# The first x of an eight-block adapter, loaded in halves around the second quarter of W_down

## The diff under test

The x^T of blocks 0 and 1 comes in two gathers each, of 128 rows of 2 KB: chunks 0 to 3 ahead of the second quarter of W_down, chunks 4 to 7 behind it. TensorE waits for the second gather ahead of chunk 4, and ScalarE's sum of squares of block 1 waits for both and stands one place later. VectorE makes the row numbers of the halves in one more instruction, and splits the biases ahead of its register loads instead of behind them.

```diff
+            def load_part(s, part):
+
+                pool.indirect_dma_start(transposed(s)[:, part * (H // 2):(part + 1) * (H // 2)], None,
+                                        x.rearrange("r (q n) -> (r q) n", q=2),
+                                        bass.IndirectOffsetOnAxis(part_row_at[:, s, part:part + 1], 0)
+                                        ).then_inc((xT_loaded, rest_loaded)[part][s], DMA)
+
...
             load_w(0, 0)
-            pool.wait_ge(rows_indexed, 1)
-            load_half(0, X_T)
-            load_half(1, X_T)
+            pool.wait_ge(parts_indexed, 1)
+            load_part(0, 0)
+            load_part(1, 0)
             load_w(0, 1)
+            load_part(0, 1)
+            load_part(1, 1)
             pool.wait_ge(halves_indexed, 2)
             load_w(0, 2)
             load_half(2, X_T)
...
             def square_x(s):
                 act.wait_ge(xT_loaded[s], DMA)
+                if s < FLOATS:
+                    act.wait_ge(rest_loaded[s], DMA)
...
             square_w(0, 0, wsquares_ready)
+            square_w(0, 1, wsquares_ready)
             square_x(1)
-            square_w(0, 1, wsquares_ready)
             square_w(0, 2, wsquares_ready)
...
+                dve.wait_ge(rows_indexed, 1)
+                dve.scalar_tensor_tensor(out=part_row_at[:, :, :],
+                                         in0=half_row_at[:, 0:FLOATS, X_T:X_T + 1].broadcast_to([P, FLOATS, 2]), scalar=1,
+                                         in1=whole(EITHER, EITHER + 2).unsqueeze(1).broadcast_to([P, FLOATS, 2]),
+                                         op0=ALU.logical_shift_left, op1=ALU.bitwise_or).then_inc(parts_indexed, 1)
...
+            split_biases()
             load_registers(SECOND, THIRD)
-            split_biases()
...
                     if c == 0:
                         pe.wait_ge(xT_loaded[s], DMA)
+                    if c == HC // 2:
+                        pe.wait_ge(rest_loaded[s], DMA)
```

More of the change, by code:

```diff
@@ L87 @@
 LESS_SECOND, FIRST_ROW, ROLE_ROWS = LESS_FIRST + 1, LESS_FIRST + 2, LESS_FIRST + 2 + R
-CONSTS = ROLE_ROWS + R
+EITHER = ROLE_ROWS + R
+CONSTS = EITHER + 2
 def constants():
@@ L110, in constants @@
     c[:, FIRST_ROW:ROLE_ROWS] = p[:, None] == PARTS * np.arange(R)
-    c[:, ROLE_ROWS:CONSTS] = p[:, None] // PARTS == np.arange(R)
+    c[:, ROLE_ROWS:EITHER] = p[:, None] // PARTS == np.arange(R)
+    c[:, EITHER:CONSTS] = np.tile(np.arange(2, dtype=np.int32), (P, 1)).view(np.float32)
     return c
@@ L168, in adapter @@
         row_at = sb("row_at", [P, N], I32)
+        part_row_at = sb("part_row_at", [P, FLOATS, 2], I32)
         half_row_at = sb("half_row_at", [P, N, 2], I32)
@@ L211, in adapter @@
         halves_indexed, rows_indexed, placed = sem("halves_indexed"), sem("rows_indexed"), sem("placed")
+        parts_indexed = sem("parts_indexed")
         biases_loaded, bias_cleared = sem("biases_loaded"), sem("bias_cleared")
@@ L236, in adapter @@
         xT_loaded = [sem(f"xT_loaded{s}") for s in range(N)]
+        rest_loaded = [sem(f"rest_loaded{s}") for s in range(FLOATS)]
         xsum_ready, xpow_ready = sem("xsum_ready"), sem("xpow_ready")
```

## What the kernel has to compute

```python
h = jnp.einsum('bsh,bhk->bsk', hidden_states, W_down[role]) + b_down[role][:, None, :]
h = jax.nn.gelu(h, approximate=False)
u = jnp.einsum('bsk,bkh->bsh', h, W_up[role]) + b_up[role][:, None, :]
y = hidden_states + u
mean = jnp.mean(y, axis=-1, keepdims=True)
var = jnp.mean(jnp.square(y - mean), axis=-1, keepdims=True)
yn = (y - mean) * jax.lax.rsqrt(var + LN_EPS)
return yn * gamma[role][:, None, :] + beta[role][:, None, :]
```

## Baseline

| what | us |
|---|---|
| median of 3 timed runs | 144.87 (130.82 to 150.73) |
| the profiled execution | 127.13 |
| its span on the slowest core | 125.3 |
| TensorE busy in it | 100.4 (80%) |
| VectorE busy in it | 89.4 (71%) |
| ScalarE busy in it | 66.3 (53%) |
| GpSimd busy in it | 47.2 (38%) |

### One profiled run, no edit

The page is one execution under the profiler, slowest core; times in us unless marked ns, Lnnn a source line. Parts: engine busy times, 40 slices in busy tenths (PEclk is TensorE's granted clock), DMA queues, the critical chain, the costliest instruction groups (busy, mean ns, idle before and its releaser), DMA issues.

```text
span 125.3 us, 1642 instructions; the slowest of 8 cores (123.8 to 125.3 us)
## 1 busy us (share of the span) xinstructions
PE 100.4 (80%) x438; PEld 48.0 (38%) x438; DVE 89.4 (71%) x192; ACT 66.3 (53%) x94; POOL 47.2 (38%) x54
## 2 busy tenths in 40 slices
PE   0000399999999999999999999999999999997000
PEld 0000144444445444444445455444445445455000
DVE  0540499275995698699969699569997799399820
ACT  4003073036995999699977957970444042244200
POOL 5068798750048106888300000510034538301530
PEclk9999999999999999999999999999999999999955
DMA  3028999999999999999995000120012440610313
GB/s 25 10 69 239 269 366 295 337 329 322 323 315 327 353 322 345 335 315 329 318 340 191 3 0 0 72 101 0 0 76 94 167 173 0 280 55 3 139 42 154
DMA packets 5355, 23.29 MB, mean 186 GB/s; under 512 B 857, under 2 KB 857, under 8 KB 4194
## 3 DMA queue, kind: packets, MB, share of 16 engines
q0 software_dynamic: 5040, 23.07, 54.9%
q1 hardware_dynamic: 306, 0.11, 1.0%
HBM read 18.98 MB, written 4.19 MB: 185 GB/s over the span
## 4 chain that ended last, share of the span: by engine, by line
PE 79%; DMA 8%; issue 4%; DVE 3%; POOL 2%; POOLq 1%; SPq 0%; DVEq 0%
PE u_ps L1078 28%; PE z_ps L1067 17%; PE z_ps L1017 14%; PE z_ps L1056 8%; PE u_ps L1030 6%; DMA xT<-x,half_row_at 5%; PE hT_ps L999 3%; DMA const<-consts 3%; PE u_ps L1084 2%; PE z_ps L1005 1%; POOLq L124 1%; DVE rows L844 1%; POOL stage L323 1%; POOL out L346 1%; POOL norm L342 0%
## 5 line engine op out<-in xcount | busy, mean ns | idle before, releaser
L1078 PE MATMUL u_ps<-weights,hT 128*128 (+1 forms) x168 | 37.0, 371 | 0.0
L1017 PE MATMUL z_ps<-stage,xT 128*128 128x512 f32 x32 | 17.3, 699 | 14.7 <-DMA xT<-x,half_row_at 14.7
L1078 PEld LDWEIGHTS u_ps<-weights,hT 128*128 128x128 f16 x168 | 16.2, 98 | 17.4
L346 POOL DMA_INDIRECT out<-rows,row_at x8 | 9.1, 1139 | 32.7 <-DVE rows L844 32.5
L1067 PE MATMUL z_ps<-weights,x 128*128 x96 | 21.4, 379 | 0.0
L481 ACT ACTIVATE spread<-rows,moments 128x1024 bf16<-128x1024 f32 x7 | 8.0, 1145 | 15.6 <-DVE moments L784 15.6
L1017 PEld LDWEIGHTS z_ps<-stage,xT 128*128 128x128 f32 x32 | 6.8, 225 | 22.9 <-issue 22.9
L1067 PEld LDWEIGHTS z_ps<-weights,x 128*128 128x128 f16 x96 | 9.2, 98 | 10.9
L431 ACT ACTIVATE weights<-stage 128x1024 bf16<-128x1024 f32 (+1 forms) x5 | 7.0, 1393 | 11.2 <-DMA stage<-w_down,quarter_at 9.0
L844 DVE SCALAR_TENSOR_TENSOR rows<-rows,norm,gamma_beta_at 128x1024 f32<-128x1024 f32 x8 | 10.3, 1283 | 2.4 <-POOL norm L342 1.6
L329 POOL DMA_INDIRECT rows<-x,half_row_at x8 | 10.8, 1345 | 2.4 <-issue 2.4
(11 more groups left out here) (128 smaller groups left out, 133.6 us busy)
## 6 DMA issues: line engine op xcount, KB each, us to landing
rows<-x,half_row_at POOLq DMA_INDIRECT x8, 10.7
out<-rows,row_at POOLq DMA_INDIRECT x8, 3.4
xT<-x,half_row_at POOLq DMA_INDIRECT x6, 10.1
rows<-biases SPq DMA_DIRECT2D x1, 54.0 KB
const<-consts SPq DMA_DIRECT2D x1, 47.5 KB, 3.2
stage<-w_down,quarter_at POOLq DMA_INDIRECT x2
weights<-w_up,up_half_at POOLq DMA_INDIRECT x2, 11.7
weights<-w_down,down_half_at POOLq DMA_INDIRECT x2, 16.0
```

Of the source, the lines that this page charges most:

```text
L346: pool.indirect_dma_start(out, bass.IndirectOffsetOnAxis(row_at[:, s:s + 1], 0), result(s), None).then_inc(stored[s], DMA)
L1017: pe.matmul(z_ps[:, s, :], transposed(s)[:, c * P:(c + 1) * P], staged(0, c * K, K), start=(c == 0), stop=False)
L1078: pe.matmul(out, hT[:, s % HTRING, a, c, :], w_at(rank[s], UP, w, c * H + first, end - first), start=(c == 0 and a == HI and w == HI), sto ...
```

## Expected

The prediction took TensorE's wait for its first x, then its nearly gapless work, to bound the kernel. An earlier start of 2.2 us less 0.2 of waiting gave 2.0 us, so 127.1 became 125.2 us, range 123.0 to 142.0.

## Timing with the edit

Slower: a run takes 3.2% more time than it did.

The kernel became slower: the ratio to the kernel before is 1.0318 (95% interval 1.0255 to 1.0381), with medians of 131.38 us after and 129.80 us before. The medians hold some executions in which one die ran slower; the ratio leaves these out, and so it is the number to use. The profiled execution took 130.33 us against 127.13, its longest span 128.5 us against 125.3: 3.2 us more.

A forecast was written before the change was run, and what follows sets the result against it.

The forecast's parts named there:

- The start: Block 0's first half of x lands near 12.4 us and TensorE starts near 12.5, some 2.2 us sooner.
- The issue of the second half: Two added GpSimd descriptor issues, about 1.25 us each, put W_down's second half 2.5 us later, at 14.3 instead of 11.79.
- the biases and the register loads trade places and VectorE reaches the squares as before: On VectorE, ahead of the squares: swapping the bias split and the register loads leaves its arrival there unchanged; no size given.
- The landing: W_down's second half, same 2 MB ahead in queue, lands about 0.4 us later; 0.1 to 0.3 us of waiting may remain.
- The slack: The power of W_down's second half, ready at 22.93 us, was read by TensorE only at 25.45: 2.5 us of slack.
- The clock: Slower case: second half 2.5 us later, TensorE stalled early runs slowly some 2 us longer, 129.2 us; chance of slower 0.10.
- The sum: Gain of 2.2 less 0.2, so 2.0 us, taken from the profiled 127.1 us to forecast 125.2 us.

## Review

### Why the prediction was wrong

The forecast was 125.2 us, 2 us faster; the kernel became 3.2% slower. The main cause is that the second half of W_down came too late for a TensorE that started earlier: issued at 15.45 to 17.28 us instead of 11.77 to 12.18, squared by ScalarE from 23.89 to 25.46 instead of 21.03 to 22.87. Two delays of the issue add up, over the means of the eight cores: 2.5 us for the two added gathers, and 2.0 us because the bias split, VectorE's splitting of the biases that the change put earlier, stretches GpSimd's issues. With the bias split put back behind the register loads, and nothing else, the kernel was no longer slower (ratio 0.9937). TensorE, having begun at 12.43 to 13.36 us, ran out of work and stood idle for 1.27 to 3.76 us, and on five of the eight cores it came back at a lower clock.

Point by point:

- The start. Forecast: first product near 12.5 us, 2.2 us sooner. It came at 12.54 on the slowest core, so the first half of x did land as estimated. But 2.2 us is the gain of the core that had the latest start (14.70 us); over the mean of the eight cores it was 1.2 us (13.96 to 12.78).
- The issue of the second half. Forecast: 2.5 us later, for two added descriptor issues, at 14.3 us. Those two issues did cost that: with the bias split put back, the half was issued at 14.10 to 14.79. The step that failed is "the biases and the register loads trade places and VectorE reaches the squares as before". It looked at VectorE alone and put the cost for GpSimd at nothing. The bias split, moved almost 5 us earlier, falls on the gathers that matter, and it stretches GpSimd's issues from 0.95 to as much as 2.58 us, so that the half was issued 4.5 us later and not 2.5. Put first alone, with x whole, the bias split delayed the half's issue to 13.52 to 14.07 and changed the time by nothing (ratio 1.0004).
- The landing. Forecast: 0.4 us later, because the same 2 MB are ahead in the queue. Over the means of the eight cores, an issue 2.5 us later (bias split put back) made the half 0.8 us later, twice the forecast; one 1.8 us later (bias split first, x whole) made it 0.2 us earlier; both together, 4.5 us, made it 2.7 us later. So each time 1.7 to 2.0 us of the delay cost nothing, and what went beyond came through whole: from its issue to its squaring the half took 10.1 us before and 8.1 to 8.4 in these three. With both delays the transfer engines ran short: their busy share between 15 and 20 us was 0.72 to 0.90 on the eight cores, against 0.95 to 1.04 before and 0.87 to 1.02 with either delay alone.
- The slack. Forecast: 2.5 us between the power of W_down and TensorE's reading of it. That is what core 2 showed, the slowest core, with the latest start (14.70 us). On the other seven cores of the same trace it was 0.06 to 0.93 us (read as the start of TensorE's sum less the end of the power). So there was little to gain in the first place, and this step failed too: with the bias split put back, TensorE started up to 2 us earlier, the slowest core read the power at 25.20 instead of 25.45 us, and the kernel gained 0.6% (ratio 0.9937). The earlier start ended in the next wait.
- The clock. The forecast named an early stall with a low clock, behind a half that comes 2.5 us later, as the way to be slower, gave 129.2 us for it, and held it unlikely. That came about, with a half 2.7 us later, but through a stretch that the forecast did not have. The five cores that stood idle longest (3.76 us on core 0) had a granted clock of 0.66 or 0.67 between 25 and 30 us, a mean of the levels of 1.2 and 2.4 GHz; the other three had 1.00. The same six instructions took 2.82 us at full speed and 4.29 on core 0, a loss of 1.5 us where the forecast allowed 2. With three float32 products, whose result is never read, put into TensorE's idle time, the clock stayed at 1.00 on all cores and the ratio fell from 1.032 to 1.019.
- The sum. 127.1 less 2.0 is 125.1, not 125.2. That the time measured lies below the upper end of the range, 142.0 us, says nothing for the steps: that end was set for the spread of the timed runs.

The loss can be read from the slowest cores. Before, the power is summed at 25.45 us and the span ends at 125.3, 99.9 us later. After, it is summed at 27.13, and the span ends at 128.5, 101.4 us later. So 1.7 us of the 3.2 are the late half and 1.5 us are the clock; with the idle time filled, the distance is 99.9 us again (27.32 to 127.2).

Why VectorE's passes hold up an issue of GpSimd is told by the traces only as far as the two stretch together, wherever the bias split stands, and by how the stretched issues end. One that a cast caught ends 0.11 to 0.17 us behind that cast, as the issue of 2.57 us does (0.16); one that began well inside a pass, a cast or an instruction with two inputs, and met no further cast, ends 0.80 to 0.84 us behind it. The Trainium skill, "SBUF — State Buffer", section "Who interferes with whom", says that the two engines share a pair of ports to SBUF: a cast in VectorE's two-port mode, once it has the pair, shuts GpSimd out for its whole length, and an instruction with two SBUF inputs holds up a GpSimd instruction that reads SBUF. The trace agrees with that in when the stretched issues end; that these casts ran in the two-port mode is shown by no run here. One thing was not tried: to leave the bias split early and do its casts on another engine.

### What to carry to other kernels

Before moving work on VectorE to an earlier place, look at what GpSimd issues there: a stretched descriptor issue delays every gather behind it, and two delays that cost nothing singly may cost time when they add up. Read slack from all cores, not from the slowest one alone: its late start makes the slack behind it look large. An earlier start is worth only the distance to the next wait, and if TensorE then stands idle, it may pay a second time in clock.

### What the runs showed that was not expected

- An indirect gather of 128 rows costs GpSimd about 0.95 us and 0.27 to 0.30 us between issues, whether its rows are 2 KB or 4 KB (0.95 us for x's halves, 0.94 for whole blocks, undisturbed), so halving a gather doubles its issue.
- Not every overlap stretches. In the changed kernel (core 0) the issue that began at 14.37 us, 0.06 us behind the start of VectorE's 1.84 us instruction with two inputs, took 0.95 us; the next, begun at 15.62 under the same instruction, ended 0.83 us behind that one's end (16.15). It was so on every core of all five kernels: begun 0.01 to 0.06 us behind the start of that instruction an issue took its usual time, begun 1.22 to 1.31 us behind it took 1.35 to 1.40. And an issue that began 0.53 to 0.84 us ahead of the first cast kept its usual time, while the cast took up to 1.21 us instead of 0.94. Why the start decides is left open here.
- VectorE's register loads, which the trace shows only as idle time, took long. With the bias split behind them, the ten loads in a row left VectorE idle for 6.52 us ahead of its first pass (core 0). In the changed kernel, where the bias split stands between the first load and the other nine, core 0 was idle for 0.97 and 3.91 us. Why that is less together is left open.
